# Whole-partition context loads and no filler products in the last cross-attention; one engine for the mixtures' layer norm

## The chip, the core and the metric

The kernel runs on one core of a Trainium2 chip, as one launch. The metric is the device time of that launch in microseconds (us); lower is better. The core has a matrix engine (TensorE), a vector engine (VectorE), a scalar engine (ScalarE), GpSimd, and SyncE, which here issues most of the DMAs. Engines run their own instruction streams and meet at semaphores.

## The reference

The input `x` is 32 batches of 32 tokens with 256 features; `ctx_768` is 32 batches of 257 context rows with 192 features. Twelve blocks follow one another, each `x = x + block(layernorm(x), ...)`. Three of them are touched by the change:

```python
# block 10, L3_xattn: one head of width 256 over the batch's own 257 context rows
x1 = layernorm(modality1, ln1_g, ln1_b)        # modality1 = layernorm(x)
x2 = layernorm(ctx_768, ln2_g, ln2_b)
q, k, v = x1 @ Wq + bq, x2 @ Wk + bk, x2 @ Wv + bv
attn = softmax(einsum('bqe,bke->bqk', q, k) * E ** -0.5)
x = x + einsum('bqk,bke->bqe', attn, v) @ Wo + bo

# blocks 9 and 12, L2_ffn and L3_ffn: 8 experts, the best two of each token,
# the first with at most 160 rows for one expert
```

The data are float32 throughout. The reference's softmax, layer norms and the routing of both mixtures are computed on the chip; the host only transposes, pads and lays out inputs.

## The kernel before, in words

The 1024 tokens stand as 8 tiles (`TILES`) of 128 partitions, 4 batches to a tile (`PER_TILE`). The stages run one after another, and each stage writes one instruction stream for each engine by hand; the order of the work is the order in which these streams are written, and the semaphores.

**The last cross-attention, `stage_xattn3`.** The key projection is folded into the queries: `qk1` and `qk2` (128 and 66 rows) are the queries brought to the context's own 192 features, with two more rows for the mean and the constant of the context's layer norm. Scores are then products with the raw, transposed context, and the probabilities are multiplied with the raw context rows; the value and output projections come after that. The moments of the context rows were stored by an earlier stage (`cn.rows` in DRAM, `cn.stat` in SBUF).

The context is streamed by tile through three ring slots (`RING`). For tile t SyncE issues

- `load_keys(t)` (L3107): `T1` (128 features) and `T2` (64 features) from `ctxT`, which is stored by batch, feature, key, so that each (feature, batch) is a run of 257 numbers, 1028 bytes; and two rows of moments from `cn.rows`. It waits for `scores_done` of tile t-3.
- `load_rows(t)` (L3115): `N`, for each batch 2 x 128 context rows of 192 numbers, 768 bytes each, into a slot whose rows are 194 wide, as one DMA for each of the four batches; and `N1`, the 257th row of each batch. It waits for `pv_done` of tile t-3, and SyncE issues nothing behind it meanwhile: keys of tile t+1 stand behind rows of tile t.

GpSimd's `moments` (L3155) copies two columns of moments into the slot, columns 192 and 193 of `N`. It also adds the output bias `bo` to all of `x` (L3170), which VectorE waits for before its first addition (L3434).

TensorE goes through steps s = 0 to 12 (L3285). Step s holds `scores(s)`, `turn_probs(s-1)` (transposes of the probabilities), `turn_out(s-3)`, from s = 5 on `values` in odd steps and `project` in even ones, and last `probs_ctx(s-2)`. Step 0 also has the second half's `queries(1)`, and step 1 its `to_context(1)`. Ahead of `scores` stand 12 products of the identity matrix with itself, in bf16, whose result nobody reads (`keep_busy`, L3212), and ahead of `turn_probs` 8 of them (L3223). In text and rows these are the fills. The wait for the tile's keys (L3213) stands behind the 12 fills. `scores(s)` waits for `T_loaded`, `probs_ctx(t)` for `N_loaded`, for the moments and for the transposed probabilities.

**The layer norm, class `Norm`.** Statistics are VectorE's, the reciprocal root is GpSimd's, for half of the tiles at a time. With `shared=True` VectorE normalises tiles 0, 1, 4, 5 (L144) and ScalarE tiles 2, 3, 6, 7 (L183); ScalarE does all four of its own before it copies the first transposed half out of PSUM (L188 to L194). Both mixtures, `stage_moe_capacity` and `stage_moe`, use it so. TensorE transposes all eight tiles (L173) before the gate's products (L2370).

**The gather of `stage_moe_capacity`.** An expert's 160 rows come in two parts by two indirect DMAs (L2579) on one semaphore; `turn_x` (L2615) waits for both and then transposes them.

## Time and profile before

| | before |
|---|---|
| median of 3 runs | 1828.22 us (1828.09 to 1834.95) |
| profiled execution, its own time | 1832.07 us |
| its span | 1830.2 us |
| TensorE matmul busy | 1617.5 us, 88% of the span |
| VectorE busy | 1098.7 us, 60% |
| ScalarE busy | 834.8 us, 46% |
| GpSimd busy | 793.8 us, 43% |
| granted TensorE clock, mean | 0.952 of full |

The span runs from the first to the last instruction; the profiled execution's own time has 1.9 us around it. A granted clock of 1.00 is TensorE's 2.4 GHz, 0.50 is 1.2 GHz. Busy shares are averages over twelve stages with different limits, so the stage in question has to be read in its own stretch: its first instruction is at 1474.2 us of the span, its last at 1570.9.

### The profile page before, as it was taken

To read this page: it belongs to the slowest core of one execution; us is meant where nothing else is said; L and a number is where in the kernel's file an instruction comes from. 1 tells how busy PE (TensorE), PEld (TensorE's weight loads), DVE (VectorE), ACT (ScalarE), POOL (GpSimd) and SP (SyncE) were. 2 spreads that over 40 slices of the span, in tenths; PEclk is the share of its full clock that TensorE was granted. 3 is DMA by queue.
4 is the path that set the end of the run, shared out by engine and by line. 5 is a ranking of instruction groups with operands and counts; after the bars stand their busy time and mean duration, and the time that the engine had idled before them with its cause. 6 is when DMAs were issued, how large, how long until landed. Compare 5 with 4: busy or idle time off the path is not lost. (4 is left out here: it accounts for less than half of the span.)

```text
span 1830.2 us, 36024 instructions
## 1 busy us (share of the span) xinstructions
PE 1617.5 (88%) x12865; PEld 1368.3 (75%) x12865; DVE 1098.7 (60%) x3039; ACT 834.8 (46%) x2419; POOL 793.8 (43%) x934
## 2 busy tenths in 40 slices
PE   7999999767887999988899999969978968868998
PEld 6899988635556999965799888955648935458997
DVE  4888877469854888845576676736961122363332
ACT  4666666313324888842566666631013212223332
POOL 7656566163337999832211111125743420203332
PEclk9999999988897999999899999989988989988999
DMA  8554544200013434301533323333028285671222
GB/s 256 173 172 154 171 159 155 99 2 1 1 29 117 143 123 143 132 18 50 180 124 101 122 99 124 99 109 116 1 54 257 28 199 158 222 254 36 37 36 30
DMA packets 139264, 205.16 MB, mean 112 GB/s; under 512 B 21282, under 2 KB 106978, under 8 KB 138578
## 3 DMA queue, kind: packets, MB, share of 16 engines
q1 hardware_dynamic: 131794, 193.55, 32.9%
q0 software_dynamic: 6720, 8.79, 3.1%
q8 instruction: 106, 1.74, 0.4%
q14 instruction: 68, 0.56, 0.1%
q10 hardware_dynamic: 576, 0.52, 0.1%
HBM read 162.48 MB, written 41.14 MB: 111 GB/s over the span
## 5 line engine op out<-in xcount | busy, mean ns | idle before, releaser
L856 DVE TENSOR_SCALAR xattn_oT<-bank,xattn_last 128x256 f32<-128x256 f32 x256 | 111.8, 478 | 90.7 <-PE bank L676 90.7
L762 ACT ACTIVATE xattn_probs<-bank,xattn_negmax 128x257 f32<-128x257 f32 x256 | 123.7, 483 | 66.7 <-DVE xattn_negmax L837 66.6
L767 ACT ACTIVATE xattn_probs<-xattn_probs,xattn_rsum 128x257 f32<-128x257 f32 x256 | 131.8, 515 | 1.4 <-DVE xattn_rsum L841 1.4
L1082 POOL TENSOR_SCALAR xattn_probs<-xattn_probs,xattn_rsum 128x257 f32<-128x257 f32 x128 | 119.5, 934 | 24.4 <-DVE xattn_rsum L1319 24.4
L837 DVE TENSOR_REDUCE xattn_negmax<-bank 128x1 f32<-128x257 f32 x256 | 106.7, 417 | 34.8 <-PE bank L649 33.3
L656 PE MATMUL bank<-ident,xattn_probs 128*128 128x128 f32 x512 | 104.3, 286 | 8.0 <-ACT xattn_probs L767 7.5
L846 DVE TENSOR_TENSOR xattn_probsT_lo<-bank,xattn_probsT_hi 128x256 fp32r<-128x256 f32 x256 | 105.2, 411 | 9.8 <-ACT xattn_probsT_hi L773 8.7
L773 ACT CAST xattn_probsT_hi<-bank 128x256 fp32r<-128x256 f32 x256 | 95.3, 372 | 32.7 <-PE bank L656 28.6
L594 POOL COPY ctx_stat<-xattn_mv 128x2 f32<-128x2 f32 x32 | 6.0, 188 | 238.4 <-DVE xattn_mv L870 238.4
L46 PE MATMUL bank<-ident 128*128 128x256 bf16 x506 | 73.6, 297 | 33.1 <-DVE xattn_ln_stats L129 21.5
L645 PE MATMUL bank<-xattn_ctxT,xattn_qk_hi 128*128 128x258 f32 x256 | 94.0, 367 | 0.5 <-DVE xattn_qk L833 0.5
L46 PEld LDWEIGHTS bank<-ident 128*128 128x128 bf16 x506 | 47.5, 105 | 60.6 <-DVE xattn_ln_stats L129 24.4
L550 POOL TENSOR_SCALAR xattn_ctxT<-xattn_rawT 128x514 fp32r<-128x514 f32 x32 | 49.7, 1552 | 98.6 <-issue 93.5
L2181 POOL TENSOR_TENSOR scan_product<-scan_state,scan_qT 128x512 f32<-128x512 f32 x64 | 75.6, 1182 | 36.7 <-DVE scan_state L2319 36.4
L671 PE MATMUL bank<-xattn_probsT_hi,xattn_ctxN 128*128 128x256 f32 x256 | 84.9, 332 | 4.9 <-DVE xattn_oT L856 3.4
L2910 PE MATMUL bank<-moe_xinT,moe_w_now 128*128 128x128 f32 x736 | 87.6, 278 | 0.0
L2910 PEld LDWEIGHTS bank<-moe_xinT,moe_w_now 128*128 128x128 f32 x736 | 85.8, 195 | 0.1
L627 PE MATMUL bank<-xattn_qT,xattn_wk 64*128 64x128 f32 x1024 | 73.3, 283 | 12.8 <-DVE xattn_qT L822 10.0
L2868 POOL DMA_INDIRECT out_dram<-moe_y_slots,moe_row_u x23 | 36.4, 1584 | 109.5 <-DVE moe_y_slots L3035 106.6
L2920 PE MATMUL bank<-moe_w,moe_hT 128*128 x368 | 83.1, 379 | 0.0
L2319 DVE TENSOR_TENSOR_SCAN scan_state<-bank,scan_decay 128x264 f32<-128x264 f32 x128 | 81.4, 689 | 1.3
L627 PEld LDWEIGHTS bank<-xattn_qT,xattn_wk 64*128 64x128 f32 x1024 | 62.2, 187 | 21.9 <-issue 12.4
(500 smaller groups left out, 5303.9 us busy)
## 6 DMA issues: line engine op xcount, KB each, us to landing
xattn_ctxT<-ctx_partsT SPq DMA_DIRECT2D x64, 516.0 KB, 4.0
xattn_ctxN<-ctx_partsN SPq DMA_DIRECT2D x64, 384.0 KB, 4.2
ctx_partsT<-xattn_ctxT SPq DMA_DIRECT2D x32, 516.0 KB, 3.0
moe_w<-in_L_ffn_W SPq DMA_DIRECT2D x16, 1024.0 KB, 12.8
ctx_partsN<-xattn_ctxN SPq DMA_DIRECT2D x32, 384.0 KB, 3.7
moecap_w_early<-in_L_ffn_w SPq DMA_DIRECT2D x10, 1024.0 KB, 9.4
xattn_rawN<-in_ctx SPq DMA_DIRECT2D x32, 192.0 KB, 2.7
xattn_raw<-in_ctx SPq DMA_DIRECT2D x32, 192.0 KB, 4.6
```

The costliest lines, as they stand in the source:

```text
L46: self.nc.tensor.matmul(self.bank[bank][:, 0:2 * P], same[:, 0:P], same[:, 0:2 * P], start=True, stop=True)
L627: mm = nc.tensor.matmul(bank[:, k * P:(k + 1) * P], wk_s[r, h // 2, g % 2 * P:(g % 2 + 1) * P], qT[r, h // 2, :], start=True, stop=True, t ...
L645: nc.tensor.matmul(out, unit(qk1[0]), part(0, 0), start=True, stop=False)
L656: mm = nc.tensor.transpose(TB[n % 2][:, c * P:(c + 1) * P], probs[:, n % RING, c * P:(c + 1) * P], core.ident[:, :])
L762: nc.scalar.activation(probs[:, n % RING, :], SB[n % 2][:, 0:KV], ACT.Exp, bias=negmax[:, n % RING:n % RING + 1], accum_out=psum[:, n % RI ...
L767: nc.scalar.mul(probs[:, n % RING, :], probs[:, n % RING, :], rsum[:, n % RING:n % RING + 1]).then_inc(norm_ready, 1)
L773: nc.scalar.copy(probsT[0][:, n // 2 % PAIRS, :, n % 2, :], TB[n % 2][:, 0:2 * P].rearrange("p (c n) -> p c n", c=2)).then_inc(probsT_hi_r ...
L837: nc.vector.tensor_reduce(negmax[:, n % RING:n % RING + 1], SB[n % 2][:, 0:KV], AX.X, ALU.max, negate=True).then_inc(negmax_ready, 1)
L846: nc.vector.tensor_tensor(lo, TB[n % 2][:, 0:2 * P].rearrange("p (c n) -> p c n", c=2), hi, ALU.subtract).then_inc(probsT_ready, 1)
L856: nc.vector.tensor_scalar(oT[k][:, heads, b, :], by_head(OB[:, k * 2 * P:(k + 1) * 2 * P]), last[:, k, j * PER_TILE + b:j * PER_TILE + b + ...
L1082: nc.gpsimd.tensor_scalar(probs[:, n % RING, :], probs[:, n % RING, :], rsum[:, n % RING:n % RING + 1], None, ALU.mult).then_inc(norm_read ...
L2910: mm = nc.tensor.matmul(H[n % 2][k][:, f * P:(f + 1) * P], w1_now[:, c, at:at + P], xinT[:, n % 2, c, :], start=(c == 0), stop=(c == CD - 1))
```

## The change

- Three new arrays are laid out on the host: `ctxT_tiles` (tile, feature, batch and key), so that one partition of `T1` or `T2` is one run of 4 x 257 numbers, 4112 bytes; `ctx_tiles` (tile, partition, then batch, chunk and 194 columns, of which the last two are zero), one run of 6208 bytes for a partition of `N`; and `ctx_ends` for `N1`, one run.
- `load_rows` issues two DMAs in place of five, and they now also write columns 192 and 193. So `moments` waits for the tile's rows to have landed in place of `pv_done`, and its calls for tiles 3 to 6 stand between the additions of `bo`.
- Both `keep_busy` calls of this stage's loop are removed.
- Both mixtures' `Norm` loses `shared=True`: VectorE normalises all eight tiles.
- `stage_moe_capacity` has a semaphore for each part of the gathered rows, and `turn_x` transposes part 0 before it waits for part 1.

```diff
--- before.py
+++ after.py
@@ -2501,7 +2501,7 @@
     with ExitStack() as ctx:
         st = Stage(core, ctx, "moecap")
         cw.rest(st)
-        ln = Norm(st, shared=True)
+        ln = Norm(st)
         bank = [b[:, :] for b in core.bank]
         UP, XT, YT, YO = bank[0:4], bank[4], bank[5], bank[6]
         RANK, TAKEN = bank[6], bank[7][0:HC, 0:BLOCKS]
@@ -2528,7 +2528,7 @@
         loaded = st.sem("loaded")
         stored, begun = st.sem("stored"), st.sem("begun")
         blocks_ready, places_ready, taken, rows_ready = st.sem("blocks_ready"), st.sem("places_ready"), st.sem("taken"), st.sem("rows_ready")
-        x_loaded = [st.sem(f"x_loaded{k}") for k in range(XS)]
+        x_loaded = [[st.sem(f"x_loaded{k}_{a}") for a in range(PARTS)] for k in range(XS)]
         x_turned, xT_ready, share_ready = st.sem("x_turned"), st.sem("xT_ready"), st.sem("share_ready")
         up_done, hT_ready, down_done = st.sem("up_done"), st.sem("hT_ready"), st.sem("down_done")
         yT_ready, y_turned, y_copied = st.sem("yT_ready"), st.sem("y_turned"), st.sem("y_copied")
@@ -2577,7 +2577,7 @@
                 for a in range(PARTS):
                     at = n * PARTS + a
                     nc.gpsimd.indirect_dma_start(x_slots[:, n % XS, a, :], None, rows.x,
-                                                 bass.IndirectOffsetOnAxis(ap=row_u[:, at:at + 1], axis=0)).then_inc(x_loaded[n % XS], 16)
+                                                 bass.IndirectOffsetOnAxis(ap=row_u[:, at:at + 1], axis=0)).then_inc(x_loaded[n % XS][a], 16)
 
             def add(n):
                 pool.wait_ge(y_copied, n + 1)
@@ -2613,11 +2613,11 @@
             mm.then_inc(taken, 1)
 
             def turn_x(n):
-                pe.wait_ge(x_loaded[n % XS], (n // XS + 1) * 16 * PARTS)
                 if n:
                     pe.wait_ge(xT_ready, n)
-                for c in range(CD):
-                    for a in range(PARTS):
+                for a in range(PARTS):
+                    pe.wait_ge(x_loaded[n % XS][a], (n // XS + 1) * 16)
+                    for c in range(CD):
                         o = (c * PARTS + a) * HC
                         mm = nc.tensor.transpose(XT[:, o:o + HC], x_slots[:, n % XS, a, c * P:(c + 1) * P], core.ident[0:HC, 0:HC])
                 mm.then_inc(x_turned, 1)
@@ -2722,7 +2722,8 @@
             nc.vector.scalar_tensor_tensor(row_u[:, :], TAKEN, -1.0, nobody[:, :], ALU.add, ALU.add).then_inc(rows_ready, 1)
 
             def shares(n):
-                dve.wait_ge(x_loaded[n % XS], (n // XS + 1) * 16 * PARTS)
+                for a in range(PARTS):
+                    dve.wait_ge(x_loaded[n % XS][a], (n // XS + 1) * 16)
                 nc.vector.tensor_copy(share[:, n, :], x_slots[:, n % XS, :, D + n]).then_inc(share_ready, 1)
 
             def results(n):
@@ -2782,7 +2783,7 @@
     PICKS, MOST = TOP * TILES, TOKENS // P
     with ExitStack() as ctx:
         st = Stage(core, ctx, "moe")
-        ln = Norm(st, shared=True)
+        ln = Norm(st)
         bank = [b[:, :] for b in core.bank]
         H, Y, XT = [bank[0:2], bank[2:4]], bank[4:6], bank[6:8]
         RANK, COUNT, TAKEN = bank[7][:, 0:TILES * E], bank[7][:, TILES * E:(TILES + 1) * E], bank[4][:, 0:BLOCKS]
@@ -3099,26 +3100,22 @@
         EXTRA = bank[6:8]
         block = ctx.enter_context(nc.Block())
 
-        def tile_rows(a, t):
-            return a[t * PER_TILE:(t + 1) * PER_TILE]
-
         @block.sync
         def _(sp):
             def load_keys(t):
-                z, of, sem = t % RING, tile_rows(d["ctxT"], t), T_loaded[t % RING]
+                z, of, sem = t % RING, d["ctxT_tiles"][t], T_loaded[t % RING]
                 if t >= RING:
                     sp.wait_ge(scores_done, t - RING + 1)
-                sp.dma_start(T1[:, z], of[:, 0:C1, :].rearrange("b p k -> p b k")).then_inc(sem, 16)
-                sp.dma_start(T2[0:C2, z], of[:, C1:CTX, :].rearrange("b p k -> p b k")).then_inc(sem, 16)
+                sp.dma_start(T1[:, z].rearrange("p b k -> p (b k)"), of[0:C1, :]).then_inc(sem, 16)
+                sp.dma_start(T2[0:C2, z].rearrange("p b k -> p (b k)"), of[C1:CTX, :]).then_inc(sem, 16)
                 sp.dma_start(T2[C2:K2, z], cn.rows[0:2, t * PER_TILE:(t + 1) * PER_TILE, 0:KV]).then_inc(sem, 16)
 
             def load_rows(t):
-                z, of, sem = t % RING, tile_rows(d["ctx_768"], t), N_loaded[t % RING]
+                z, sem = t % RING, N_loaded[t % RING]
                 if t >= RING:
                     sp.wait_ge(pv_done, t - RING + 1)
-                for b in range(PER_TILE):
-                    sp.dma_start(N[:, z, b, :, 0:CTX], of[b, 0:KCH * P, :].rearrange("(c p) f -> p c f", p=P)).then_inc(sem, 16)
-                sp.dma_start(N1[:, z, :, 0:CTX], of[:, KV - 1:KV, :].rearrange("b p f -> p b f")).then_inc(sem, 16)
+                sp.dma_start(N[:, z].rearrange("p b c f -> p (b c f)"), d["ctx_tiles"][t]).then_inc(sem, 16)
+                sp.dma_start(N1[:, z].rearrange("p b f -> p (b f)"), d["ctx_ends"][t:t + 1, :]).then_inc(sem, 16)
 
             column = lambda name, a, b: d[p + name][a:b].rearrange("(p a) -> p a", a=1)
             sp.dma_start(gx[:, :], d[p + "ln1_g_cols"]).then_inc(x_loaded, 16)
@@ -3154,8 +3151,7 @@
 
             def moments(t):
 
-                if t >= RING:
-                    pool.wait_ge(pv_done, t - RING + 1)
+                pool.wait_ge(N_loaded[t % RING], (t // RING + 1) * 32)
                 of = cn.stat[:, 0:2, :, t * PER_TILE:(t + 1) * PER_TILE].rearrange("p k c b -> p b c k")
                 nc.gpsimd.tensor_copy(N[:, t % RING, :, :, CTX:AUG], of).then_inc(moments_ready, 1)
                 of = last_stat[:, t * PER_TILE:(t + 1) * PER_TILE, 0:2]
@@ -3168,7 +3164,9 @@
             ln.all_ready(pool)
             for t in range(TILES):
                 nc.gpsimd.tensor_tensor(core.x[:, t, :], core.x[:, t, :], bo[:, :], ALU.add).then_inc(bo_added, 1)
-            for t in range(RING, TILES):
+                if t % 2 and t // 2 + RING < TILES:
+                    moments(t // 2 + RING)
+            for t in range(RING + TILES // 2, TILES):
                 moments(t)
 
         @block.tensor
@@ -3208,8 +3206,6 @@
                 pe.wait_ge(qk_ready, 2 * (t // 4 + 1))
                 if t >= 2:
                     pe.wait_ge(scaled_ready, t - 1)
-                if t >= 1:
-                    core.keep_busy(12, t % 2)
                 pe.wait_ge(T_loaded[z], (t // RING + 1) * 48)
                 for b in range(PER_TILE):
                     r, q = slice(b * SEQ, (b + 1) * SEQ), slice(t * P + b * SEQ, t * P + (b + 1) * SEQ)
@@ -3220,7 +3216,6 @@
             def turn_probs(t):
                 if t:
                     pe.wait_ge(probsT_ready, 2 * t)
-                core.keep_busy(8, 2)
                 pe.wait_ge(probs_ready, t + 1)
                 for c in range(KCH):
                     nc.tensor.transpose(TB[:, c * P:(c + 1) * P], probs[:, t % 2, c * P:(c + 1) * P], core.ident[:, :])
@@ -3230,7 +3225,7 @@
             def probs_ctx(t):
                 z = t % RING
                 pe.wait_ge(probsT_ready, 2 * (t + 1))
-                pe.wait_ge(N_loaded[z], (t // RING + 1) * 80)
+                pe.wait_ge(N_loaded[z], (t // RING + 1) * 32)
                 pe.wait_ge(moments_ready, 2 * (t + 1))
                 if t >= 2:
                     pe.wait_ge(o_ready, t - 1)
@@ -3496,6 +3491,11 @@
     ends = np.pad(ctx[:, -1, :], ((0, 0), (0, 2 * P - ctx.shape[2])))
     data["ctx_last"] = np.ascontiguousarray(ends.reshape(BATCH, 2, P).transpose(2, 1, 0))
     data["ctxT"] = np.ascontiguousarray(np.swapaxes(data["ctxA"], 1, 2))
+    by_tile = np.pad(ctx, ((0, 0), (0, 0), (0, 2))).reshape(TILES, PER_TILE, ctx.shape[1], -1)
+    chunked = by_tile[:, :, :-1].reshape(TILES, PER_TILE, 2, P, -1)
+    data["ctx_tiles"] = np.ascontiguousarray(chunked.transpose(0, 3, 1, 2, 4)).reshape(TILES, P, -1)
+    data["ctx_ends"] = np.ascontiguousarray(by_tile[:, :, -1]).reshape(TILES, -1)
+    data["ctxT_tiles"] = np.ascontiguousarray(ctx.reshape(TILES, PER_TILE, ctx.shape[1], -1).transpose(0, 3, 1, 2)).reshape(TILES, ctx.shape[2], -1)
 
 
     HEADS, HD = 16, 16
```

## Rows read from the trace of the kernel before

**Rows 1.** Windows: busy us of each engine (instructions), granted clock, DMA share, GB/s.
```profile
1500.00:1505.00 5.00, 5.00 (x31) 2.24 (x24) 0.85 (x2) 1.69 (x3) 1.71 (x3) 1.00 1.12 264
...
1520.00:1525.00 5.00, 3.94 (x26) 2.26 (x27) 0.85 (x2) 0.51 (x1) 0.00 (x0) 0.54 0.88 238
...
1553.00:1571.00 18.00, 14.15 (x99) 8.65 (x97) 3.33 (x9) 5.23 (x13) 0.00 (x0) 1.00 0.00 1
```
**Rows 2.** Waits of TensorE, 1492 to 1571: us in total, times, longest.
```profile
PE bank L3216 <- DMA xattn_T<-ctx_rows: 7.5, 4, 3.8
```
**Rows 3.** Groups by line, TensorE, 1492 to 1571: the fills.
```profile
L46 PE MATMUL bank<-ident 128*128 128x256 bf16 x148 | 19.6, 281 | 0.0
```
**Rows 4.** Timeline, TensorE, steps 0, 1 and 3: start, us, what [idle before].
```profile
1493.21 3.70 PE L3191 MATMUL bank<-xattn_xT,xattn_wq 128*128 128x512 f32 x8
...
1499.74 0.67 PE L3216 MATMUL bank<-xattn_T,xattn_qk 128*32 128x257 f32 x8 [1.52 <-DMA xattn_T<-ctx_rows]
...
1511.92 0.66 PE L3216 MATMUL bank<-xattn_T,xattn_qk 128*32 128x257 f32 x8
...
1512.95 1.05 PE L46 MATMUL bank<-ident 128*128 128x256 bf16 x8
...
1513.84 0.38 PE L3226 MATMUL bank<-ident,xattn_probs 128*128 128x128 f32 x2
...
1515.73 1.48 PE L46 MATMUL bank<-ident 128*128 128x256 bf16 x12
```
**Rows 5.** Timeline, steps 4 to 8 and the stage's last addition.
```profile
1521.06 1.11 PE L3216 MATMUL bank<-xattn_T,xattn_qk 128*32 128x257 f32 x8 [3.84 <-DMA xattn_T<-ctx_rows]
...
1522.96 1.89 PE L46 MATMUL bank<-ident 128*128 128x256 bf16 x8
...
1527.74 1.49 PE L46 MATMUL bank<-ident 128*128 128x256 bf16 x12
...
1529.15 0.66 PE L3216 MATMUL bank<-xattn_T,xattn_qk 128*32 128x257 f32 x8
...
1535.28 1.48 PE L46 MATMUL bank<-ident 128*128 128x256 bf16 x12
...
1537.02 0.67 PE L3216 MATMUL bank<-xattn_T,xattn_qk 128*32 128x257 f32 x8 [0.26 <-DMA xattn_T<-ctx_rows]
...
1542.57 1.48 PE L46 MATMUL bank<-ident 128*128 128x256 bf16 x12
...
1552.09 1.05 PE L46 MATMUL bank<-ident 128*128 128x256 bf16 x8
...
1570.17 0.69 DVE L3417 TENSOR_TENSOR x<-x,bank 128x512 f32<-128x512 f32 x1 [4.54 <-PE bank L3275]
```
**Rows 6.** Timeline: a wait for the weights, and the issue of tile 5's rows.
```profile
1496.16 0.51 ACT L3324 ACTIVATE xattn_probs<-xattn_scaled,xattn_negmax 128x257 f32<-128x257 f32 x1 [4.08 <-DMA xattn_bo<-in_L_xattn_bo]
...
1527.87 1.96 SPq L3120 DMA_DIRECT2D xattn_N<-in_ctx  x4
```
**Rows 7.** Windows: runs of 4128 and 3072 bytes (917), of 4096 and 1024 (1585).
```profile
917.00:918.00 1.00, 1.00 (x10) 0.92 (x10) 0.91 (x4) 1.00 (x4) 1.00 (x2) 1.00 0.99 396
...
1585.00:1590.00 5.00, 5.00 (x17) 3.04 (x16) 1.50 (x2) 0.74 (x2) 0.00 (x0) 1.00 1.06 372
```
**Rows 8.** One tile, 900 to 1000: its 516 KB loads from issue to landing.
```profile
DMA to landing us min/median/max: 3.2/3.4/5.1
```
**Rows 9.** The chain that ended last: start, us, what (the second mixture's norm).
```profile
1625.94 0.35 DVE moe_ln_shift L140
...
1626.32 1.09 ACT xn L183 x2
...
1628.41 5.96 PE bank L2370 x32
```
**Rows 10.** Timeline: two tiles normalised on VectorE; the first gathered rows turned.
```profile
1380.22 0.79 PE L2622 MATMUL bank<-ident,moecap_x_slots 80*128 80x80 f32 x4 [5.47 <-DMA moecap_x_slots<-moecap_rows,moecap_row_u]
...
1624.28 0.73 DVE L144 TENSOR_SCALAR xn<-x,moe_ln_mv,moe_ln_rstd 128x256 f32<-128x256 f32 x2
```

## The prediction, made before the result was known

> **What bounds the kernel now.** I read the page first, for the engines' shares, and put no weight on them: they mix twelve stages. The chain that ended last is printed only back to the last mixture; that mixture's norm I take from it [rows 9]. For the cross-attention I read windows, then TensorE's waits and groups, then the timeline step by step.
>
> The windows [rows 1] show full DMA queues with poor throughput: share 1.12 moves 264 GB/s. TensorE waits 7.5 us for keys, in four places [rows 2]. That is not all that loads cost, for the 12 fills run ahead of the wait and hide some of it: 148 fills are 19.6 us of busy time [rows 3]. So a step has three limits, and the reader should see which is last.
>
> (a) TensorE's own work W. Step 3 goes from 1511.92 to 1515.73, less 0.89 of fills (1512.95 to 1513.84) [rows 4], and a little for the tail of the last product: 3.0 us. Step 5, with the values, is 6.13 - 0.89 = 5.3; step 6, with the projection, 5.55 - 0.89 = 4.7; step 4, at a lower clock, 6.68 less about 1.6 of fills = 5.1 [rows 5]. (b) The fills, some 2.4 us a step. (c) A round trip L: rows of tile t+3 are issued when step t+2 ends, keys of tile t+4 behind them, and step t+4 opens with those keys. With S and E for start and end, S(k) is at least E(k-2) + L. Step 4 ended at 1527.74, the issue began at 1527.87, and step 6 got its keys at 1537.02 [rows 5, 6]: L = 9.3.
>
> Ahead of step 4 TensorE stood idle for 3.84 us [rows 5], and the granted clock went to its half level: 0.54 over 1520 to 1525 [rows 1].
>
> **The change part by part.** *Layout.* A tile is 779 KB of keys and 776 KB of rows, 1.59 MB, in 5 DMAs instead of 8. Runs of 3 to 4 KB move at 396 GB/s [rows 7]; I take 390, so half a tile takes 2.05 us, against 3.0 at 264. The trace has no 6208-byte runs. A 516 KB load lands 3.4 us after its issue [rows 8]; 1.35 of this are bytes at 390, so 2.05 is fixed, and a tile is 2.05 + 4.1 = 6.15. With one issue more on the way, 0.49 (four take 1.96 [rows 6]), L = 6.6. Bounds: 5.95 (shortest landing of 3.2, no issue) and the 9.3 of before; I stay near the first, since the row it rests on has runs like the new ones.
>
> *Rows that bring their own moments' columns.* `moments` now waits for landed rows. Behind it on GpSimd stand the additions of `bo`, and VectorE waits for all of these ahead of its first addition to x, with `sums` behind. The last two follow tile 5's rows: issued when step 4 ends, landed 4.1 us later, two additions of some 0.7; step 6's product, which the addition needs anyway, ends some 4 us after that. `probs_ctx` runs two steps behind its rows. So I cost it at nothing; each us by which rows were over 4 us late would come out of step 6.
>
> *Fills.* Their time goes wherever the keys are already there. Where they are not, TensorE now idles, and the clock may pay for it.
>
> *The sum, step by step.* TensorE is free after `queries(1)` at 1493.21 + 3.70 = 1496.9; step 1 began at 1499.74, behind a wait for keys [rows 4]. The weights queued ahead of these landed at 1496.16 [rows 6]; the two half tiles ahead of them are now 1.0 us shorter each: 1494.2, and 2.05 for keys 1: 1496.2. So S1 = 1496.9. Then 1.1 of scores, 3.7 of `to_context(1)` (eight products of the shape of `queries(1)`), 0.4 of transposes: S2 = 1502.1. Step 2 is step 3 without `turn_out`, 2.8: E2 = 1504.9. Keys 3 come four half tiles after keys 1, at 1504.4, so S3 = 1504.9, E3 = 1507.9; before, 1515.7.
>
> S4 = E2 + 6.6 = 1511.5. TensorE has idled for 3.6 us, near the 3.84 after which the clock fell, so I let it fall once, for some 6.5 us as then: W = 5.1, E4 = 1516.6; before, 1527.7.
> S5 = E4 (keys 5 are there at 1511.5 + 4.1 = 1515.6); 5.3, and 0.8 for work still at half clock: E5 = 1522.7; before, 1535.3.
> S6 = E4 + 6.6 = 1523.2, E6 = 1527.9; before, 1542.6.
> S7 = E5 + 6.6 = 1529.3, W as in step 5: E7 = 1534.6; before, 1552.1, so 17.5 earlier. Behind it the last eight fills go, 0.9; the rest up to the last addition at 1570.17 [rows 5] has no loads and stays. The stage gives 18.4 us.
>
> *Norm, in both mixtures.* The second half's factors are ready at 1625.94; ScalarE normalises two tiles from 1626.32 to 1627.41, then copies; the gate starts at 1628.41 [rows 9]. Now VectorE takes four tiles at 0.36 each [rows 10], to 1627.4; the last transposes end some 0.3 later; ScalarE, free, has copied the first half by then. The gate starts at 1627.7, 0.7 earlier; the other mixture has the same order. Each could gain 1.1 (ScalarE's own tiles gone from the path) or lose 0.7 (the second copies hold up the gate's second half). I take 0.7 each, the step-by-step value: 1.4.
>
> *Two parts.* The first gathered rows are turned in 0.79 us after a wait for DMA [rows 10]; half of that moves into the wait: 0.4. For later experts `up` covers the transposes.
>
> Sum: 18.4 + 1.4 + 0.4 = 20.2. The profiled execution took 1832.07, so its like takes 1811.9. The median of the runs is 3.85 lower than the profiled time: I forecast 1808.
>
> **The rivals.** *A: the layout does nothing.* Half a tile stays at 3.0 us and L at 9.3; only fills go. Step 1 stays at 1499.74, S2 = 1504.9, E2 = 1507.7; keys 3 at 1499.74 + 4 x 3.0 = 1511.7, E3 = 1514.7; S4 = 1517.0, E4 = 1520.0; S5 = E3 + 9.3 = 1524.0 after 4 us idle, so mostly at half clock, 8.3, E5 = 1532.3; E6 = 1537.0; S7 = 1541.6, idle for 4 us again, E7 = 1549.9. That is 2.2 earlier, with the eight fills, norm and parts 4.9: 1823. For it: runs of 4096 and 1024 bytes move at 372 [rows 7], so run length alone does not explain the loop's 264. Against: the rows of the earlier stage, at 396.
> The Trainium skill speaks for A ("DMA: Bandwidth & Descriptors", Specifications: 512 bytes are enough for line rate); by that rule 768 and 1028 bytes are already at it, and the time is 1823. The trace disagrees so far: at a full share the loop has 264 GB/s, not 372 to 396. The same page ("How a descriptor splits into AXI transactions") charges extra for runs that start unaligned, as those of 1028 bytes do.
>
> *B: the clock, on the other side.* Keys 1 come as late as before, TensorE idles from 1496.9 to 1499.7, the clock goes to half, and without fills never comes back. Scores of step 4 took 1.90, of step 3 1.03 [rows 4, 5]: factor 1.84 on TensorE's work. S2 = 1499.7 + 9.6 = 1509.3, E2 = 1514.5, E3 = 1520.0, S4 = 1521.1, E4 = 1526.6, E5 = 1536.4, E6 = 1545.0, E7 = 1554.8. The rest, 17.9, has 14.15 of products [rows 1], so 11.9 more: 1584.6, which is 13.7 after the 1570.9 of before, less 1.8: 1840, slower. It decides once steps 2 to 7 all run at half (20.3 us). For it: the fall ahead of step 4. Against: 1553 to 1571 ran with eight fills and short waits at a clock of 1.00 [rows 1].
> The Trainium skill ("TensorE: Matmul & The Clock Gate", HAM oscillation) describes a loop whose products are shorter than its DMA wait and which is throttled again at each tile; that would be B. The trace agrees for one wait and not for the tail.
>
> *C: bytes faster, round trip not.* L stays 9.3 because small transfers or completions set it. S4 = 1514.2, E4 = 1519.3, E5 = 1525.4; S6 = 1528.6 after 3.2 idle, at half clock 8.6, E6 = 1537.2; E7 = 1542.5: 9.6 earlier, 10.5 with fills. With 0.7 lost in each norm and 0.4 won it is 9.5: 1819.
>
> **How the numbers follow.** Chances: forecast 0.74, C 0.12, A 0.09, B 0.05. Low end: L = 5.95, no fall of the clock: S4 = 1510.9, E4 = 1513.9, E5 = 1520.3, E6 = 1525.0, S7 = 1526.3, E7 = 1531.6; 20.5 + 0.9 + 2.2 + 0.4 = 24.0, 1804; I allow 1803. High end: C, 1819. Beyond it lie A and B, 0.14. About 0.5% (9.1 us) is what a measurement of this kernel tells from no change: faster means under 1819.1. Faster 0.85 (forecast, nearly all of C), same 0.10 (A, the rest of C), slower 0.05 (B).
>
> **What would show it.** Right: windows of the loop near 390 GB/s at a full share; L of 6 to 7 from the end of a step to the scores two steps on; no product of line 46 in the loop; the stage's last addition 17 to 22 us earlier; one dip of the clock near step 4; both gates' first product 0.7 earlier against the factors. Wrong: L near 9 (C), under 300 GB/s (A), half clock over several steps or the tail (B), or VectorE waiting for GpSimd's `bo` at step 6.

## The result, and the profile after

On the chip of the first comparison the changed kernel took 1820.02 us (median of 6 runs, 1814.74 to 1821.20), the kernel before 1833.56 (6 runs): ratio 0.9928, 95% interval 0.9907 to 0.9948. It is faster, as forecast, but by 13.5 us and not by 20.2, and 1.02 us above the upper end of the range. Two later comparisons of the same pair gave 0.9953 (0.9929 to 0.9977) and 0.9952 (0.9931 to 0.9973). In the later comparisons taken together the kernel before ran 135 times, median 1830.9 (1820.7 to 1843.0); the changed one ran 30 times, the first comparison included, median 1820.8 (1814.0 to 1832.2): 10 us.

The profiled execution took 1820.75 us against 1832.07, 11.3 less. By stage: the cross-attention from its first statistics to the end of its last addition 89.6 us in place of 96.5; the first mixture 119.2 in place of 121.2; the last mixture 206.2 in place of 209.2.

TensorE's waits from 1492 us to the end of the stage (us in total, times, longest) answer to [rows 2]; 5 waits in place of 4, and no fills ahead of them any more.

```profile
PE bank L3212 <- DMA xattn_T<-ctx_rows: 6.8, 5, 2.8
```

Windows of the loop, with the columns of [rows 1]. The first answers to 1500 to 1505 there: at a full DMA share, 315 GB/s in place of 264, where I had put 390. The others are the surprise: TensorE is busy through 15 us and more, at the half clock.

```profile
1500.00:1505.00 5.00, 4.83 (x37) 2.13 (x39) 1.23 (x5) 1.88 (x3) 0.14 (x2) 1.00 1.02 315
...
1515.00:1520.00 5.00, 5.00 (x45) 2.05 (x41) 1.59 (x6) 1.21 (x3) 1.70 (x4) 0.50 0.49 165
1520.00:1525.00 5.00, 5.00 (x26) 2.50 (x19) 1.48 (x5) 1.71 (x4) 1.10 (x4) 0.50 0.85 297
1525.00:1530.00 5.00, 5.00 (x36) 1.99 (x40) 0.33 (x2) 0.98 (x3) 0.58 (x1) 0.50 0.11 24
1530.00:1535.00 5.00, 5.00 (x26) 3.29 (x17) 1.36 (x4) 1.57 (x4) 0.32 (x2) 0.56 0.89 313
```

The timeline of TensorE at the opening of steps 1, 3, 4, 5, 6 and 7 and VectorE's last addition answer to [rows 4, 5]. Steps 3 and 4 wait 2.31 and 2.82 us for their keys; from step 4 on the eight score products take 1.11 us in place of 0.67, and a wait is back only at step 7.

```profile
1497.96 0.67 PE L3212 MATMUL bank<-xattn_T,xattn_qk 128*32 128x257 f32 x8 [1.21 <-DMA xattn_T<-ctx_rows]
...
1508.33 0.67 PE L3212 MATMUL bank<-xattn_T,xattn_qk 128*32 128x257 f32 x8 [2.31 <-DMA xattn_T<-ctx_rows]
...
1514.21 1.11 PE L3212 MATMUL bank<-xattn_T,xattn_qk 128*32 128x257 f32 x8 [2.82 <-DMA xattn_T<-ctx_rows]
...
1519.62 1.10 PE L3212 MATMUL bank<-xattn_T,xattn_qk 128*32 128x257 f32 x8
...
1529.33 1.11 PE L3212 MATMUL bank<-xattn_T,xattn_qk 128*32 128x257 f32 x8
...
1536.85 0.67 PE L3212 MATMUL bank<-xattn_T,xattn_qk 128*32 128x257 f32 x8 [0.33 <-DMA xattn_T<-ctx_rows]
...
1561.84 0.69 DVE L3412 TENSOR_TENSOR x<-x,bank 128x512 f32<-128x512 f32 x1 [6.21 <-PE bank L3270]
```

In the chain of the last mixture, [rows 9] of before, ScalarE is gone: VectorE, eight transposes, the gate. The gate's 32 products take 3.49 us in place of 5.96.

```profile
1617.54 0.48 DVE xn L144
...
1618.07 1.41 PE bank L173 x8
1619.48 3.49 PE bank L2370 x32
```

### The profile page after: what moved, and what is told of

The parts are those of the page before. It is cut to its first block and busy times, and to the rows that moved or that the text cites. A ratio compares the mean times of both kernels' runs of the same rounds, so it can differ in the third digit from the quotient of the medians.

```text
span 1818.9 us, 35712 instructions
## 1 busy us (share of the span) xinstructions
PE 1610.0 (89%) x12717; PEld 1355.9 (75%) x12717; DVE 1101.6 (61%) x3043; ACT 830.4 (46%) x2411; POOL 792.0 (44%) x934
## 5 line engine op out<-in xcount | busy, mean ns | idle before, releaser
L2181 POOL TENSOR_TENSOR scan_product<-scan_state,scan_qT 128x512 f32<-128x512 f32 x64 | 75.6, 1182 | 36.5 <-DVE scan_state L2319 36.2
L46 PE MATMUL bank<-ident 128*128 128x256 bf16 x358 | 51.6, 293 | 33.4 <-DVE xattn_ln_stats L129 21.8
L692 PE MATMUL bank<-xattn_oT,xattn_wv 128*64 128x128 f32 x1024 | 70.5, 281 | 10.1 <-issue 7.6
```

## Two measures for the experiments

All times of a kernel scatter by some 20 us, and most of it goes with TensorE's clock. Each run gives its span and mean granted clock, so its time at the half clock is 2 x (1 - clock) x span. Over the 135 runs of the kernel before, a straight line of time against that figure has slope 0.35 (correlation 0.84); over the 30 of the changed one, 0.36 (0.83). So beside the median I give the time that a kernel's own line shows at 175 us of half clock, about what the kernel before has. For a kernel of 10 to 12 runs this figure has a standard error of 1 to 1.5 us, and it is a correlation and no experiment:

```
kernel                                runs  median  half clock  at 175 us of it
before                                 135  1830.9    176         1830.6
changed                                 30  1820.8    189         1817.0
before, new norms                       12  1827.4    173         1829.7
before, fills gone                      10  1832.7    198         1822.6
changed, old layout                     12  1829.2    199         1822.6
changed, fills back                     10  1824.6    170         1825.8
changed, keys ahead of rows             10  1818.3    182         1815.3
changed, fills ahead of 3 steps         10  1819.6    180         1818.6
changed, four buffers                   12  1819.4    189         1816.1
four buffers, old layout                11  1821.0    189         1816.1
four buffers, scales spread in place    12  1818.5    194         1810.2
changed, no reloads                      4  1807.1    166         (too few)
```

In the one profiled execution of each, I measure from the stage's first statistics to the scores of step 7, the last that need new keys, and from there to the end of the last addition (the tail, which has no loads):

```
profiled execution                  scores 0  scores 7   end   tail
before                                17.8      71.6     96.5  24.9
before, new norms                     17.4      72.7    101.8  29.1
before, fills gone                    17.4      68.2     93.9  25.6
changed, first                        19.0      63.9     89.6  25.7
changed, second                       17.3      68.3     92.4  24.0
changed, third                        19.1      66.2     90.2  24.0
changed, fills back                   17.5      69.2     97.5  28.2
changed, old layout                   17.4      66.8     96.5  29.8
changed, keys ahead of rows           17.3      63.0     92.8  29.8
changed, fills ahead of 3 steps       19.1      61.8     85.8  24.0
changed, no reloads                   19.0      51.0     75.0  24.0
no reloads, fills back                17.3      62.2     92.8  30.6
four buffers                          19.1      59.8     83.8  24.0
four buffers, old layout              17.4      64.0     88.1  24.0
four buffers, scales by long runs     17.4      60.0     89.7  29.8
the same, fills ahead of 4 steps      17.3      59.5     87.8  28.3
four buffers, one scale row           19.0      56.1     80.2  24.0
scales spread on the chip             27.0      64.1     88.2  24.0
the same, keys two tiles ahead        26.4      54.7     79.8  25.1
the same, spread in place             22.4      54.7     90.9  36.2
```

One profile is one execution. The three of the changed kernel differ by 4.4 us at scores 7 and by 2.8 at the end, so smaller differences between two profiles show little. In four kernels (fills ahead of 3 steps; four buffers with the old layout; one scale row; keys two tiles ahead) the profiled execution was the fastest of all runs, in the two with fills back the slowest.

## The experiments

**The parts alone.** Four kernels undo or do one part.

`before`, both mixtures with `Norm(st)`, nothing else:

```diff
-        ln = Norm(st, shared=True)
+        ln = Norm(st)
```

> The kernel before with one part of the change alone: both mixtures normalise on VectorE alone; layouts, fills and the gather's semaphores are as before. Theory (norm mis-sized): the two normalisations are worth 4 to 5 us together, not 1.4, because in the last mixture the gate's 32 products come ahead of the fall of the clock (3.49 us in place of 5.96); time 1827 to 1828. Rival (the prediction's 1.4 was right and the rest came from the layout): 1830 to 1831.

1827.37 us, ratio 0.9991 (0.9974 to 1.0008): 1.6 us by the ratio, and the interval holds both theories. The profiles say more, for a mixture scatters less than the kernel: from the first statistics of the first mixture to those of the cross-attention the two profiles with the old norm took 121.2 and 121.8 us, the 18 with the new one 118.4 to 119.6 (mean 119.0); the last mixture took 209.2 and 207.3 with the old, 205.1 to 207.0 (mean 206.4) with the new. That is 2.5 and 1.9, 4.4 in all. The kernel's own times show less, 1.6 by the ratio and 0.9 at equal clock, so the size stays open, between about 1 and 4 us. This kernel has no split `x_loaded` and its first mixture took 118.5, as with the rest, so no gain of the split can be seen.

`after` with the layout undone (old loads and their counts of 48 and 80):

```diff
-                sp.dma_start(T1[:, z].rearrange("p b k -> p (b k)"), of[0:C1, :]).then_inc(sem, 16)
+                sp.dma_start(T1[:, z], of[:, 0:C1, :].rearrange("b p k -> p b k")).then_inc(sem, 16)
...
-                sp.dma_start(N[:, z].rearrange("p b c f -> p (b c f)"), d["ctx_tiles"][t]).then_inc(sem, 16)
+                for b in range(PER_TILE):
+                    sp.dma_start(N[:, z, b, :, 0:CTX], of[b, 0:KCH * P, :].rearrange("(c p) f -> p c f", p=P)).then_inc(sem, 16)
```

> The changed kernel with the layout alone undone (three buffers, fills gone, mixtures and GpSimd's order as changed). If the long packets are worth what the share of the DMA engines says (271 GB/s in place of 303 when they are full, 0.6 us per tile, where the loads pace the steps): 1824 to 1827. If the layout is worth nothing and the gain is the normalisations' and the fills': 1820 to 1823.

1829.20 us, ratio 0.9988 (0.9964 to 1.0012) against 0.9952 for the changed kernel: the layout is worth some 7 us with three buffers, and rival A of the prediction falls, for the kernel without the layout is not at A's 1823. In the profile TensorE waits 12.8 us for keys, against 6.8, 10.7 and 8.3 in the three of the changed kernel:

```profile
PE bank L3216 <- DMA xattn_T<-ctx_rows: 12.8, 5, 4.1
```

At equal clock it is 5.6 us (1822.6 to 1817.0); the rest goes with 10 us more at the half clock, which in the one profile lie in the tail (29.8 us) and not behind the longer waits.

`before` without both `keep_busy` lines of the stage:

```diff
-                if t >= 1:
-                    core.keep_busy(12, t % 2)
...
-                core.keep_busy(8, 2)
```

> The kernel before with the fills alone removed; old layout, old norms. If the fills kept the clock up in long waits (theory 'clock'), it is at half for 20 us or more of the loop and the time is the same as before or slower, 1828 to 1836 us. If fills were only time that could go, the steps with a free path gain 2.4 us each and the time is 5 to 9 us shorter, about 1822 us.

1832.68 us, ratio 1.0003 (0.9975 to 1.0032): nothing. Its line in the table suggests why: at equal clock it is 8.0 us faster, but it spends 22 us more at the half clock, which at 0.35 is 7.7. The windows of the profile show the pattern, a stretch without one product and then work at half speed:

```profile
1515.00:1520.00 5.00, 0.00 (x0) 0.00 (x0) 0.15 (x1) 0.51 (x1) 0.14 (x2) 0.67 0.88 229
1520.00:1525.00 5.00, 2.79 (x20) 1.54 (x21) 0.71 (x2) 0.00 (x0) 0.00 (x0) 0.50 0.99 270
```

The Trainium skill ("TensorE: Matmul & The Clock Gate", HAM oscillation) describes this, products throttled again after each wait for a DMA. The trace agrees: 0.50 behind 5 us without a product.

`after` with both put back:

> The changed kernel with both groups of fills put back (12 ahead of the scores, 8 ahead of the transposes), so layout and norm are new and the loop's filler is old. Theory 'clock' (the shortfall is the granted clock, which fell ahead of step 4 and stayed at half for 20.5 us): the clock stays at full through the loop but each step pays up to 2.4 us of fills; worked out step by step with a round trip of 7.4 us, the stage's last addition comes within 2 us of the changed kernel's, about 1820 us. Theory 'round trip alone' (steps wait for keys and the clock costs little): fills hide in the waits at steps 3, 4 and 7 and cost the rest, some 7 us more than the changed kernel, about 1827 us.

1824.60 us, ratio 0.9966 (0.9946 to 0.9985). That is between the two theories, 1820 and 1827. With the new layout, leaving out the fills is worth 2 to 7 us by the ratios of the three comparisons, whose intervals overlap with this one; at equal clock it is 8.8.

**What the loads cost, and what the fills cost without them.** In `after`, tiles 3 to 7 are not loaded and use the contents of tiles 0 to 2 (keys, rows and waits for them; a part of the result is another one):

```diff
                 if t >= RING:
-                    sp.wait_ge(scores_done, t - RING + 1)
+                    return
...
-                    sp.wait_ge(pv_done, t - RING + 1)
+                    return
...
-                pe.wait_ge(T_loaded[z], (t // RING + 1) * 48)
+                pe.wait_ge(T_loaded[z], 48)
```

> The changed kernel without the loads of tiles 3 to 7: their steps use the keys and rows of tiles 0 to 2 again, so part of the result is another one, with the same instructions on every engine but SyncE. No load can be late after step 2. Theory (the clock falls because small products with short gaps don't hold it, waits or no waits): a half stretch of 10 us or more is still there in steps 2 to 6, and the stage takes 82 to 87 us. Rival (waits for loads are what lets the clock fall): clock full from step 3 to the last step, stage 76 to 79 us, time about 1808.

1807.11 us, and my theory here fell: the small products hold the full clock without a fill when no load is late. Windows of it, and the scores of steps 4 and 7; scores 7 come 12.9 us earlier after the stage's start than in the changed kernel's first profile:

```profile
1510.00:1515.00 5.00, 5.00 (x83) 2.38 (x76) 2.46 (x11) 3.36 (x8) 2.75 (x8) 1.00 0.01 3
1515.00:1520.00 5.00, 5.00 (x53) 2.52 (x52) 1.67 (x6) 2.43 (x6) 0.98 (x3) 1.00 0.00 2
```
```profile
1510.80 0.66 PE L3215 MATMUL bank<-xattn_T,xattn_qk 128*32 128x257 f32 x8
...
1523.79 0.66 PE L3215 MATMUL bank<-xattn_T,xattn_qk 128*32 128x257 f32 x8
```

So late loads cost the changed kernel 15 us in the same comparison (1822.66 to 1807.11), though its waits from step 3 on add up to 5.5 in the first profile. In that profile most of it is the clock that falls behind the waits: steps 4 to 6 take 13.0 us here (1510.80 to 1523.79) and 22.3 there. The run takes the waits and the half clock away together, so it does not price the clock alone. The same kernel with both places of fills back:

> The kernel without the loads of tiles 3 to 7, with both places of fills as in the kernel before: as there, a part of the result is another one. No load is late after step 2, the clock is full with and without fills. Theory (the fills are on the path wherever no load is late: 140 of them at 132 ns, of which those ahead of steps 1 and 2 lie in waits): 15 us more than without them, stage 88 to 92 us, time 1820 to 1824; so in the kernel before most of the fills' 18.5 us lay in waits that their removal only laid open. Rival (the fills overlap with the softmax that runs on other engines, TensorE would have waited anyway): 1807 to 1811.

1821.19 us: 14.1 more, on another chip (14.6 by the two ratios), with 148 fills (18.7 us busy) and one wait for keys left.

```profile
L46 PE MATMUL bank<-ident 128*128 128x256 bf16 x148 | 18.7, 273 | 0.0
```

Where no load is late, the fills cost three quarters of their time. In the kernel before they cost 0 by the medians and 8 at equal clock; that they lay in waits there and kept the clock is the reading that fits both.

**Waits or clock.** `after` with 12 fills ahead of the scores of steps 3, 4 and 7, where it waited:

```diff
+                if t in (3, 4, 7):
+                    core.keep_busy(12, t % 2)
                 pe.wait_ge(T_loaded[z], (t // RING + 1) * 48)
```

> The changed kernel with 12 fills ahead of the scores of tiles 3, 4 and 7 alone, where TensorE waited 2.3, 2.8 and 0.3 us for keys; 12 fills take 1.5 us, so they fit into the first two waits. Theory 'clock': the clock stays at full through steps 4 to 6, which give back about 5 us: about 1815 us. Theory 'round trip alone': the same time as the changed kernel, 1820 us, or 1 us more for the fills at step 7.

The profiled execution is 7.2 us shorter, with full clock again from 1520 (below), but it is the fastest of the ten; the median is 1819.59, ratio 0.9941 (0.9920 to 0.9962), that of the changed kernel. So the theory's 1815 did not come, and fills that bring the clock back in the steps are not shown to gain time.

```profile
1515.00:1520.00 5.00, 4.63 (x35) 2.30 (x31) 1.70 (x6) 1.27 (x4) 0.00 (x0) 0.51 0.61 202
1520.00:1525.00 5.00, 4.64 (x50) 2.30 (x50) 0.47 (x3) 1.79 (x5) 1.70 (x4) 1.00 0.55 140
```

`after` with the keys of tile t+1 issued ahead of the rows of tile t:

> The changed kernel with keys of tile t+1 issued ahead of rows of tile t, so that the keys of a step no longer stand behind a wait for the step but one before it. Theory 'round trip': the waits at steps 4 and 7 go (2.8 and 0.3 us) and that at step 3 (2.3) stays, since it is the first tiles' bytes. If the waits also cause the fall of the clock, steps 4 to 6 run at full clock: the stage's last addition up to 15 us earlier, about 1806 us. Theory 'clock without cause in the waits' (small products alone do not hold the clock): the clock falls all the same and the gain is at most 3 us, about 1817 us.

1818.34 us, 0.9930 (0.9907 to 0.9953): no difference that can be told. The waits did not all go: 1.61 us at step 4 and 0.74 at step 5 are left, and the clock falls all the same, so the run does not separate the two theories.

**Buffers or bytes.** `after` with `RING = 4`, in place of 3:

> The changed kernel with four buffers for keys and rows in place of three, so that tile 3 is loaded without waiting for step 0 and each later load is issued one step earlier. Theory (the loads cause the waits, the clock's fall at half speed costs the most, and it falls behind the waits): no wait for keys longer than 1 us from step 3 on, and either no long half stretch in steps 4 to 6 (last addition about 12 us earlier after the stage's start than the 89.6 us of the changed kernel, time 1808 to 1812) or the same 20 us of half clock without any wait before it (stage 85 to 88, time 1816 to 1819). Rival (the time from the end of a step to its new keys, 7.4 to 8.2 us, is all that is short): waits gone, clock as in the changed kernel, yet steps 4 to 7 at 4.7 us each, time 1808.

1819.43 us, 0.9952 (0.9930 to 0.9974). The changed kernel was in the same comparison:

> The changed kernel once more, beside the other three: 1818 to 1821, and, run by run, a time that rises with the time its TensorE spends at the half clock, by some 0.3 us for each such us.

1822.66 us, 0.9953 (0.9929 to 0.9977). So a fourth buffer alone gives no difference that can be told. Neither theory holds: scores 7 come 4 to 8 us earlier, but waits of 1.44, 2.57 and 1.17 us stay at steps 3 to 5. The DMA engines are now full throughout (shares of 1.00 to 1.10), and they move 302 GB/s on the mean of these windows:

```profile
1496.00:1501.00 5.00, 4.73 (x24) 2.01 (x24) 1.75 (x4) 0.51 (x1) 0.33 (x2) 1.00 1.10 305
1501.00:1506.00 5.00, 1.74 (x16) 0.86 (x16) 0.60 (x1) 0.00 (x0) 0.00 (x0) 0.84 1.02 303
1506.00:1511.00 5.00, 5.00 (x19) 2.03 (x19) 0.85 (x2) 1.52 (x3) 0.33 (x2) 0.82 1.02 306
1511.00:1516.00 5.00, 3.56 (x59) 1.77 (x58) 2.30 (x8) 1.38 (x3) 0.32 (x2) 1.00 1.03 310
1516.00:1521.00 5.00, 2.43 (x40) 1.26 (x37) 1.69 (x6) 1.71 (x4) 1.69 (x4) 1.00 1.03 302
1521.00:1526.00 5.00, 4.37 (x45) 1.90 (x37) 1.73 (x6) 1.37 (x4) 1.70 (x4) 0.66 1.00 286
```

A tile of 1.59 MB takes 5.3 us at that rate, as long as TensorE's work in the longest step and more than in the others (3.0 to 5.3 us). The same with the old layout:

> The four-buffer kernel with the layout alone undone: keys and rows are read from the old tensors in runs of 1028 and 768 bytes, fills gone, mixtures and GpSimd's order as changed. Theory (with four buffers the queue is never idle and the stage runs at the load's rate, so the layout is worth the rates' difference): keys and rows at 264 to 275 GB/s in place of 303, 5.8 to 6.0 us per tile in place of 5.3, over seven tiles 4 us and more, time 1823 to 1826. Rival (the layout does nothing, the gain of the change is the fills' and the normalisation's): 1819 to 1820 as with the new layout.

1820.96 us, 0.9955 (0.9939 to 0.9970): 1.5 us more, less than the comparison can tell, and 1816.1 at equal clock like the new layout; the theory's 1823 to 1826 did not come. In the profile scores 7 come 4.2 us later, no more than two profiles of one kernel differ, and the rate is the expected one, 254 to 287 GB/s at a share of 1.11:

```profile
1500.00:1505.00 5.00, 5.00 (x47) 2.14 (x49) 1.82 (x6) 1.70 (x3) 0.33 (x2) 0.92 1.12 254
1505.00:1510.00 5.00, 3.45 (x53) 1.63 (x47) 2.17 (x9) 1.98 (x6) 1.29 (x4) 1.00 1.11 265
1510.00:1515.00 5.00, 2.12 (x17) 0.97 (x18) 0.08 (x1) 0.42 (x1) 0.40 (x1) 0.61 1.11 278
```

Over 1490 to 1525 that is 272 on the mean. So the new layout is worth some 11% of the loop's rate when the queue is full, but with a fourth buffer no time that can be told. The four-buffer kernel with the scales of tile 0 alone loaded and used for all tiles (a part of the result is another one):

```diff
-                sp.dma_start(rstd[b * SEQ:(b + 1) * SEQ, :, :],
-                             cn.rows[2, b:BATCH:PER_TILE, 0:KV].partition_broadcast(SEQ)).then_inc(rstd_loaded, 16)
+                sp.dma_start(rstd[b * SEQ:(b + 1) * SEQ, 0:1, :],
+                             cn.rows[2, b:b + 1, 0:KV].partition_broadcast(SEQ)).then_inc(rstd_loaded, 16)
```

> The four-buffer kernel with the key scales of tile 0 alone loaded and used for all tiles, 128 packets of 1028 bytes in place of 1024: a part of the result is another one, the instructions of all engines but SyncE's queue are the same. Theory (the stage is paced by the bytes in its queue, from the start to step 7's keys): 896 packets of 87 ns fewer on 16 engines, 4.9 us, so step 7's keys at 55 us after the stage's start in place of 59.8 and the time 4 to 5 us lower, 1814 to 1816. Rival (what the load gives back is lost to the clock or to TensorE's own steps): 1818 to 1820.

1814.56 us, ratio 0.9923 (0.9898 to 0.9947): the theory's time. 900 KB fewer at the start bring scores 7 forward by 3.7 us and the median by 4.9 (five runs, on another chip). This fits a stage that is paced by the bytes ahead of step 7's keys, but it is not shown: the interval overlaps with that of four buffers alone, and the profiled execution is the fastest of the five. Laying the same scales out in long runs did not help:

```diff
-                             cn.rows[2, b:BATCH:PER_TILE, 0:KV].partition_broadcast(SEQ)).then_inc(rstd_loaded, 16)
+                             cn.spread[b].rearrange("t k -> (t k)").partition_broadcast(SEQ)).then_inc(rstd_loaded, 16)
```

> The changed kernel with four buffers, and with the key scales that are spread over the partitions at the stage's start (four DMAs of 257 KB, 1024 packets of 1028 bytes) read from a second copy in DRAM, laid out by partition group, so that each partition reads one run of 8224 bytes. The copy is written in the first cross-attention, hundreds of microseconds earlier. Theory (the stage is paced by what the 16 DMA engines move, about 303 GB/s in the four-buffer run; a packet of 1028 bytes of this load took 86 ns, so the load holds them for 1024 x 86 ns / 16 = 5.5 us; 128 packets of 8224 bytes at the 20 bytes per ns of the stage's other packets would hold them for 3.3 us): everything behind it in the queue 2 us earlier, step 7's keys and the last addition too, time 1816 to 1818. Rival (the start of the stage is paced by TensorE and the layer norm): the same time as with four buffers alone, 1819 to 1820.

1819.73 us, 0.9947 (0.9926 to 0.9967), as four buffers alone: a packet of 8224 bytes took 609 ns, 13.5 bytes per ns on its engine, hardly better than the 11.8 of the 1028-byte packets in the changed kernel (87 ns). So spreading one row over 32 partitions was slow with either length. With 12 fills ahead of steps 3 to 6:

> The kernel of the line above with 12 of the 256-column fill products ahead of the scores of steps 3 to 6, where the four-buffer run waited 1.44, 2.57, 1.17 and 0.19 us for keys. Theory (the waits are there anyway and cost most through the clock that falls behind them): the fills, 1.4 us a step, lie in the waits, TensorE is at the half clock for some 10 us less in its runs, time 3 to 4 us lower, 1812 to 1815. Rival (they delay the steps as they did in the kernel before): the same or up to 3 us later, 1816 to 1821.

1819.12 us, 0.9933 (0.9908 to 0.9957). Half clock falls from 189 to 175 us and the time by 0.6 only, the rival's result. It fits steps that are paced by loads, in which a faster TensorE just waits longer.

**A version with fewer bytes.** Four buffers; the scales are loaded once (33 KB) and spread by 8 products with a 4 x 128 matrix and 8 copies on ScalarE:

```diff
+            for t in range(TILES):
+                if t >= 3:
+                    pe.wait_ge(rstd_ready, t - 2)
+                nc.tensor.matmul(bank[4 + t % 3][:, 0:KV], spread[:, :], scale_rows[:, t, :], start=True, stop=True).then_inc(rstd_done, 1)
             ln.warm(pe, 7)
```

> The four-buffer kernel with the key scales loaded once, as 4 partitions of 8 rows (33 KB in place of 1028 KB), and spread over the 128 partitions by 8 products with a 4 x 128 matrix of ones and zeros and 8 copies on ScalarE at the stage's start, where TensorE and ScalarE wait for the layer norm. Theory (bytes in the queue pace the stage, as the run with one scale showed): step 7's keys at 55 to 57 us after the stage's start and 1813 to 1816, as there. Rival (the spreading delays the start by what the bytes give back): 1817 to 1820.

1820.66 us, 0.9948 (0.9928 to 0.9968). The products run at the half clock and take 7.19 us ahead of the warming products, and the first scores come 8 us later. The time is near the rival's.

```profile
1475.61 7.19 PE L3279 MATMUL bank<-xattn_scale_rows,xattn_spread 4*128 4x257 f32 x16 [14.28 <-DMA xattn_scale_rows<-ctx_rows]
```

With the keys issued two tiles ahead of the rows as well:

> The kernel of the line above with the keys of tile t+2 issued ahead of the rows of tile t: a tile's keys are read two steps before its rows. Theory (what paces the steps is when each tile's keys land): step 7's keys come ahead of the rows of tiles 6 and 7, up to 5 us earlier, near the 51.0 us of the run without reloads, and the time is 1809 to 1812. Rival (the queue is served in the order of bytes anyway, and the rows become what is late): 1813 to 1816.

1819.54 us, 0.9940 (0.9917 to 0.9962): neither theory's time. The profiled execution, the fastest of the seven, has no wait for keys at all and took 1808.9 at a clock of 0.957; four of the seven were at 0.947 to 0.949 and 1819.5 to 1823.2. Last, the first four products in place of the 16 warming ones, the others behind the second half of the queries:

> As the kernel with the keys issued ahead (four buffers, scales spread on the chip), but with the spreading where TensorE has time: the products of tiles 0 to 3 take the place of the 16 warming products of the stage's layer norm, which they match in length (3.4 us for 3.33), and those of tiles 4 to 7 come behind the second half of the queries. In the kernel before this one the eight products and the warming products together put the first scores at 26.4 us after the stage's start in place of 19.0. Theory (bytes and start both paced the stage): first scores at 19 to 20 us, step 7's keys at 50 to 54, time 1812 to 1816. Rival (the loads pace the stage again as soon as TensorE starts earlier): waits for keys come back and the time is 1817 to 1820.

1818.47 us (1805.76 to 1827.05), 0.9926 (0.9896 to 0.9957). The changed kernel on that chip:

> The changed kernel once more, on the same chip as the two that spread the scales on the chip, so that they can be held against it without the differences between chips: 1819 to 1823.

1821.29 us, 0.9952 (0.9931 to 0.9973). The intervals overlap. First scores came at 22.4 us, later than the theory's 19 to 20, and scores 7 at 54.7, just past its 50 to 54; no wait for keys came back, so the rival's mechanism did not hold either, though its time nearly did. In this profile the clock takes the gain back: the tail, which waits for no load, ran at the half level for much of its length and took 36.2 us in place of 24.0.

```profile
1520.00:1525.00 5.00, 5.00 (x65) 3.19 (x65) 1.69 (x6) 1.71 (x4) 1.78 (x5) 1.00 0.79 304
...
1530.00:1535.00 5.00, 5.00 (x30) 1.97 (x29) 0.00 (x0) 0.84 (x2) 0.00 (x0) 0.50 0.00 0
...
1550.00:1555.00 5.00, 4.72 (x12) 3.48 (x12) 0.58 (x1) 1.02 (x3) 0.00 (x0) 0.50 0.00 0
```

At equal clock this version is 7 us ahead of the changed kernel (1810.2 to 1817.0, standard errors 1.4 and 0.8); as it runs, no version here is shown to beat it.

## Why the prediction was wrong

The direction held; two sizes in the stage's sum did not, nor did the step from the profiled time to the median. Stage times from its first statistics:

```
                        forecast  forecast with 302 GB/s  profiled
scores 1                  22.5          23.7                25.0
scores 4                  37.1          39.5                41.2
step 7 ends (E7)          60.2          63.9                69.2
last addition ends        78.1          81.8                89.6
```

**The step that failed most is "I let it fall once, for some 6.5 us as then"** (S4 to E5). In the first profile the clock fell at that place, but stayed at its half level through steps 4, 5 and 6: they took 5.4, 9.7 and 7.2 us where I had 5.1, 5.3 + 0.8 and 4.7, 6.4 us too few. Not all of this is time lost. With the corrected rate my sum waits 3.2 us for keys ahead of steps 5 to 7, and the kernel waited 0.3; so from scores 4 to E7 it is 3.6 us behind the middle column. The tail was 2.5 longer than I had, 1.7 of it clock (25.7 us in place of the 24.0 of other profiles). By this reckoning, from one profile, the clock explains 5.3 of the 11.5 us that the stage falls short. In the kernel before, fills and full steps followed the fall at once, and the row of that fall was no measure for a loop without them. Rival B had the mechanism with too low a chance; in the second profile the clock fell at B's place too, at step 1, and again at step 4:

```profile
1501.45 1.11 PE L3212 MATMUL bank<-xattn_T,xattn_qk 128*32 128x257 f32 x8 [4.10 <-DMA xattn_T<-ctx_rows]
...
1520.26 1.11 PE L3212 MATMUL bank<-xattn_T,xattn_qk 128*32 128x257 f32 x8 [5.63 <-DMA xattn_T<-ctx_rows]
```

The run without reloads shows that the long stretch needs late loads to start.

**The second is the rate.** "I take 390": the windows at 917 and 1585 us that gave it have other transfers. Here the loop moves 302 GB/s when the queue is full, so half a tile is 2.6 us, not 2.05. The middle column repeats my sum with that alone: 3.7 us. With the clock's 5.3 this is 9.0 of the 11.5; 0.8 is a tail that takes 24.0 us at full clock too, and 1.7 came ahead of scores 4, 1.3 of it ahead of scores 1, and was not traced. The round trip L was 8.2 us at S4 (1506.0 to 1514.2) and 7.4 at S7, against 6.6 forecast and 7.8 by the corrected rate; C's 9.3 did not come back. The Trainium skill ("DMA: Bandwidth & Descriptors", Specifications) gives about 358 GB/s as the limit of HBM for a core. The loop's 5 us windows stay under it, but 372 over 5 us and 396 over one [rows 7] do not, so this figure does not explain the 302.

**The third is not the stage's: "The median of the runs is 3.85 lower than the profiled time".** That came from three runs, two at 1828.1 and 1828.2 and one at 1835.0. The changed kernel's median lay 0.7 below its profiled execution. Of the 12.0 us between 1808 and 1820.02, 8.9 are the profile's (1811.9 forecast, 1820.75 measured) and 3.1 this term.

**Right:** fills had been on the path only in part; `bo` and `moments` on GpSimd cost nothing (each of VectorE's additions to x waits for TensorE's projection); the layout carries a good part of the gain with three buffers (7 of 10 us by the medians, 5.6 of 13.6 at equal clock).

**The norm came out higher, and hid a part of the miss:** 1.4 forecast, 5.0 in the two profiled executions, 4.4 on the mean of the stages, 1 to 2 by the times of the kernel with the norm alone. The start of the gate moved by the 0.7 that I had. What I left out is the clock behind it: the gate's 32 products follow one another without a pause in both kernels and take 3.64 us when the clock is full (3.49 in the chain above, which counts them from the end of the transposes). Before, they reached into half clock, with 4.52 us in the first mixture and 5.95 in the last; starting earlier, they took 3.78 and 3.64.

```profile
1628.41:1634.36 5.95, 5.95 (x32) 5.85 (x32) 0.00 (x0) 0.92 (x2) 0.00 (x0) 0.60 0.89 299
```
```profile
1619.33:1622.97 3.64, 3.62 (x34) 3.53 (x32) 0.00 (x0) 1.07 (x2) 0.00 (x0) 1.00 1.00 236
```

The first is the kernel before, the second the changed one. In the last mixture a part of it is luck: the other profiles with the new norm took 3.64 to 4.78 there, the second with the old norm 4.17. No gain of the split of `x_loaded`, 0.4 in my sum, can be seen, as above. In the two profiled executions themselves it is 6.9 for the stage, 2.0 and 3.0 for the mixtures, less 0.6 elsewhere: 11.3.

**The bounds.** The low end had no clock fall, the high end (C) two short ones, at steps 4 and 6. No end held the clock at half through three steps; I had the factor 1.84 in rival B and used it there and for single steps of A and C.

**Left open:** why the clock falls in the tail of some executions. The tail takes 24.0 us in 8 of the 20 profiles, 24.9 in the kernel before and 25.1 with the keys two tiles ahead, all at full clock (the kernel before has 16 fills in it); in the other ten it takes 1.6 to 12 us more than 24.0, with half clock in it. Open is also what the clock alone costs where loads are late, and what sets the 302 GB/s. Within one tile the rate swings:

```profile
1505.00:1506.00 1.00, 1.00 (x12) 0.31 (x4) 0.00 (x0) 0.00 (x0) 0.00 (x0) 0.50 1.06 225
1507.00:1508.00 1.00, 1.00 (x3) 0.44 (x2) 0.12 (x1) 0.51 (x1) 0.00 (x0) 0.61 1.00 347
1509.00:1510.00 1.00, 1.00 (x3) 0.28 (x2) 0.00 (x0) 0.64 (x1) 0.00 (x0) 1.00 1.09 380
```

A 4112-byte packet takes about 160 ns in the fast stretches and 300 in the slow ones, and no run tells the cause.

## What to carry to other kernels

Take a transfer rate from the same stage with its queue kept full, not from another stage, and compare time per tile at that rate with the compute of a step: it says 5.3 us against 3.7 here (scores 2 to scores 7 without reloads, 18.7 us in five steps), a load-bound loop in which shorter work turns into waits. Where fills are removed from a loop that waits, cost the clock for every step behind the first wait, at least as an end of the range, and take off the waits that slower steps fill. Three runs that lie 7 us apart are too few for the median that a forecast starts from. When single times scatter by 1%, set each run's time against its mean granted clock: medians showed no effect of the fills alone, the line suggests 8 us of work won and 8 us of clock lost.

## What the runs showed of the hardware

- The loop's products ran at the full clock without fills as long as no load was late (1.00 in all windows from step 2 on without reloads). Behind waits of 2.31 and 2.82 us TensorE ran at the half level for 20 us while busy all the time.
- One us more at the half clock goes with about 0.35 us of time, 0.35 in the kernel before and 0.36 in the changed one.
- In this loop runs of 768 and 1028 bytes move at 254 to 287 GB/s with a full share, runs of 4112 and 6208 at 286 to 310. Run length alone does not set the rate: runs of 4096 and 1024 moved at 372 in another stage [rows 7].
- Loads that spread one DRAM row over 32 partitions moved 12 to 13.5 bytes per ns and engine, with packets of 1028 as of 8224 bytes; the loop's 4112-byte packets moved 20.6 by the median in the four-buffer run (200 ns).
